# A transformer block on one core: the loop over the middle batch entries written out

### What does this kernel compute?

```python
qkv = x @ Wqkv + bqkv                       # 16 heads of size 16
scores = einsum('bhid,bhjd->bhij', q, k) / 4 + alibi_causal_bias
attn = softmax(scores) @ v
x = layernorm(x + attn @ Wo + bo)
wu, wg, wd = ternary_quant(W_up), ternary_quant(W_gate), ternary_quant(W_down)
h = silu(x @ wu.T) * (x @ wg.T)             # 1024 wide
x = layernorm(x + h @ wd.T)
```

### What does the change do?

The hardware loop becomes a Python `range`, so the body of the list LOOP_ORDER is emitted five times on each of the five engines, with `it` as an integer 2 to 6. Wait values and addresses are then constants. The same steps stand in the same order; no branch and no register arithmetic is emitted.

```diff
             for name in ("PRE", "FIRST", "SECOND"):
                 body(name, FROM[name])
-            with eng.Fori(FROM["LOOP"], FROM["SEVENTH"]) as it:
+            for it in range(FROM["LOOP"], FROM["SEVENTH"]):
                 body("LOOP", it)
             for name in ("SEVENTH", "LAST"):
                 body(name, FROM[name])
```

### What did one profiled run look like?

How to read it: one execution, slowest core, us unless ns; L and a number is a source line. 1 busy time by engine, 2 the same in 40 slices (tenths; PEclk the granted TensorE clock), 3 DMA queues, 4 the chain that set the end, 5 groups by cost and what they waited for, 6 DMA issues and landing times.

```text
span 617.0 us, 13024 instructions
## 1 busy us (share of the span) xinstructions
PE 587.3 (95%) x4080; PEld 349.6 (57%) x4080; DVE 494.2 (80%) x1258; ACT 319.1 (52%) x593; POOL 299.8 (49%) x504
## 2 busy tenths in 40 slices
PE   8889788999999999999999999999999999999995
PEld 7544354654656555664556546574556646446674
DVE  5488968996799859988599877989599877993766
ACT  2139514558347645477246644476255653576262
POOL 1315794447275535465175534564265452655234
PEclk9999998999999999999999999999999999999998
DMA  6866706025451083603543063602554053700101
GB/s 182 273 177 225 215 27 178 2 73 151 124 168 38 3 239 110 162 1 109 164 153 87 1 212 113 176 10 67 172 148 125 1 177 96 201 6 3 36 1 35
DMA packets 47724, 68.49 MB, mean 111 GB/s; under 512 B 4857, under 2 KB 43641, under 8 KB 44793
## 3 DMA queue, kind: packets, MB, share of 16 engines
q1 hardware_dynamic: 47691, 68.08, 37.3%
HBM read 38.44 MB, written 29.36 MB: 110 GB/s over the span
## 4 chain that ended last, share of the span: by engine, by line
PE 76%; DVE 6%; ACT 5%; POOL 5%; DMA 4%; issue 4%; SPq 1%; POOLq 0%; DVEq 0%
PE ring L699 16%; PE max_bank L614 10%; PE acc L648 9%; PE ring L636 9%; PE acc L716 7%; PE ring L591 7%; PE ring L672 4%; ACT probs L776 4%; PE ring L598 4%; DMA k_stack<-k_slots 2%; PE max_bank L619 2%; PE ring L656 2%; POOL probs L1046 2%; PE ring L685 1%; POOL tern_down L1089 1%
## 5 line engine op out<-in xcount | busy, mean ns | idle before, releaser
L776 ACT ACTIVATE probs<-ring 128x512 f32<-128x512 f32 x320 | 170.6, 605 | 45.8 <-PE ring L636 44.2
L1046 POOL TENSOR_SCALAR_AFFINE_SELECT probs<-probs 128x256 f32<-128x256 f32 (+1 forms) x320 | 121.1, 404 | 127.9 <-ACT probs L776 127.2
L900 DVE CUSTOM_DVE_ANT_0 max_bank<-max_bank,causal_wide 128x384 f32<-128x384 f32 (+1 forms) x256 | 157.1, 637 | 14.1 <-PE max_bank L614 10.9
L614 PE MATMUL max_bank<-k_stack,q_stack 112*128 112x384 bf16 (+3 forms) x512 | 122.2, 301 | 6.2 <-DVE neg_max L900 2.1
L1082 POOL TENSOR_TENSOR hidden_lo<-hidden,hidden_hi 128x512 f16<-128x512 f32 (+1 forms) x72 | 75.2, 1050 | 63.4 <-ACT hidden_hi L807 63.1
L636 PE MATMUL ring<-q_stack,k_stack 114*128 114x512 bf16 (+3 forms) x512 | 103.6, 300 | 1.4 <-DVE attn L925 0.5
L795 ACT ACTIVATE gating<-ring,tanh_scale 128x512 f32<-128x512 f32 (+1 forms) x72 | 45.9, 639 | 74.1 <-PE ring L699 74.1
L648 PE MATMUL acc<-probs,v_ones 128*32 128x512 f32 (+3 forms) x1024 | 79.9, 437 | 2.8 <-POOL probs L1046 2.8
L614 PEld LDWEIGHTS max_bank<-k_stack,q_stack 112*128 112x128 bf16 x512 | 46.2, 98 | 52.2 <-DVE neg_max L900 13.5
L904 DVE TENSOR_REDUCE neg_max<-max_bank 128x2 f32<-128x512 f32 (+1 forms) x96 | 63.8, 686 | 11.5 <-PE max_bank L619 9.7
L636 PEld LDWEIGHTS ring<-q_stack,k_stack 114*128 114x128 bf16 x512 | 44.6, 97 | 49.3 <-issue 17.4
(11 more groups left out here) (109 smaller groups left out, 882.4 us busy)
## 6 DMA issues: line engine op xcount, KB each, us to landing
q_stack<-qk_scratch SPq DMA_DIRECT2D x15, 768.0 KB, 6.2
k_stack<-k_slots SPq DMA_DIRECT2D x15, 768.0 KB, 7.6
qk_scratch<-qk_parts SPq DMA_DIRECT2D x16, 384.0 KB, 3.1
k_slots<-qk_parts SPq DMA_DIRECT2D x16, 384.0 KB, 2.6
xin<-x_dram SPq DMA_DIRECT2D x8, 512.0 KB, 3.5
qk_scratch<-qk_parts SPq DMA_DIRECT2D x16, 256.0 KB, 3.0
k_slots<-qk_parts SPq DMA_DIRECT2D x16, 256.0 KB, 2.3
res<-x_dram SPq DMA_DIRECT2D x8, 512.0 KB, 3.5
```

What stands on the lines that cost most here:

```text
L614: mm = pe.matmul(max_bank[k][:, width * i:width * (i + 1)], q_stack[0:MAX_ROW, 4 * g + h, P * tile:P * (tile + 1)], k_stack[0:MAX_ROW, 4 * ...
L776: rg.drained(act.activation(probs[:, g % 2, n, :], rg.bank(step)[:, :], ACT.Exp), step)
L900: dve.tensor_tensor_reduce(scores, scores, causal_wide[:, SEQ - width:SEQ], -1.0, LOWEST_START, ALU.add, ALU.min, neg_max[:, g, first_col: ...
L1046: return pool.affine_select(out=v, in_=v, compare_op=ALU.is_ge, fill=0.0, base=0, pattern=([[0, blocks]] if blocks > 1 else []) + [[1, P]] ...
```

### What were the times without the change?

| what | before |
|---|---|
| median of three runs | 618.66 us |
| span of the profiled execution | 617.0 us |
| busy: TensorE (PE) | 587.3 us, 95% |
| busy: VectorE (DVE) | 494.2 us, 80% |
| busy: ScalarE (ACT) | 319.1 us, 52% |
| busy: GpSimd (POOL) | 299.8 us, 49% |
| instructions counted | 13024 |
| share of the chain that ended last | PE 76%, DVE 6%, ACT 5%, POOL 5%, DMA 4%, issue 4% |
| DMA queues that carry instructions | 17 packets, 0.28 MB, and 16 packets, 0.13 MB |

### What happened to the run time?

Run time went up by 0.56%.

The written-out kernel is slower: median 623.24 us over 12 executions (618.96 to 626.49) against 619.1 us for the kernel before (12 executions, 617.27 to 621.83). The ratio is 1.0056, with a 95% interval of 1.0031 to 1.0081, so 1.9 to 5.0 us are lost.

What follows compares the result with a forecast made beforehand. The prediction took TensorE to bound the loop. From the measured 618.66 us it took off 2.0 us of register work over five iterations and about 0.3 us for hand-overs, giving 616.3 us, range 613.0 to 619.6 us.

Steps and rivals of the forecast that it cites:

- That TensorE bounds the loop: In the five looped iterations, TensorE was said to be busy 69.89 to 70.01 us of 70.63 to 70.70 us each.
- the turn of the loop costs nothing: At 302.45 us, the new iteration's first projection was said to follow the old one's output projection on TensorE without a gap.
- The branch itself has nothing to give back: At the turn between looped iterations, removing the branch was said to save TensorE nothing.
- The register term: Register arithmetic ahead of waits, mainly at GpSimd's masks: 0.4 us saved an iteration, 2.0 for five, plus 0.3 for VectorE hand-overs.
- The gap with register work between two of GpSimd's masks: The chain's gap with the L448 entries, 292.59 to 292.98 us, 0.39 us long, taken as removable in each iteration.
- The 1.64 us for five masks in the second iteration: GpSimd's masks in the written-out second iteration, set against 2.40 us in the loop: a surplus of at most 0.76 us.
- The way to the other side: Fetching five body copies stalls an engine about 1 us in each of four added copies: about 620.5 us; slower, chance 0.13.
- the evidence taken against it: The second iteration, already straight-line code, showed 1.64 us for the same five masks and no stop of about 1 us.

### Why was the prediction wrong?

The prediction was 616.3 us, faster by 2.3 us. Measured were 623.24 us against 619.1 us, slower by 0.56% (0.31 to 0.81%). Two steps failed: the fetch of the longer code, which the sum left at nothing, and the register work, which it put at 2.3 us.

**That TensorE bounds the loop, and that the turn of the loop costs nothing: right.** All looped iterations of the kernel before take 70.4 to 70.7 us with TensorE busy 69.8 to 70.0 us, and no gap stands at the turn from one to the next.

**"The branch itself has nothing to give back": right, but the loop was read only for what it costs, not for what it saves.** This is the step that failed. The two traces of the kernel before show no instruction packet from about 305 to 520 us and one in the 80 us before: after its first pass the body is run again almost without being fetched. Written out, the code is fetched all the way, 16 more packets of 16 KB for TensorE and 13 of 8 KB for the other engines, each in flight for 0.3 to 1.9 us. At 417 us of the changed kernel fifteen of the sixteen packet pairs of a small transfer had been moved by 417.65 us and the last pair started at 418.54 us, as an instruction packet of 1.17 us ended; the landing took 3.39 us instead of 1.7, and TensorE waited 0.24 us for it. More was lost on a larger path: the store of parts of K to DRAM took 3.85 us instead of 1.95 with an instruction packet beside it, so the read back came late, and TensorE was 0.36 us later at its second group of projections in the third iteration; 0.43 and 0.60 us in two iterations of a second trace. The loop's five iterations took 354.12 and 355.02 us in two traces of the changed kernel, 353.36 and 353.12 us in two of the kernel before, and TensorE waits for transfers there only in the changed one.

**The main cause of the loss is thus that written-out code has to be fetched beside data that TensorE waits for.** With TensorE's loop alone written out the kernel took 621.77 us against 619.59; with the other four engines' alone 620.82; with all five 623.44. TensorE's half, with 2.5 times the added bytes, has the larger loss (2.2 against 1.2 us; the smaller is not clear of zero by itself, and in its one trace no added packet is seen to cost time). In the two traces of the changed kernel, ten of the 80 small transfers of the loop had a packet of 16 KB in flight while their data moved, and landed in 2.1 to 3.4 us; the other 70 landed within 1.94 us. That a long packet does this without carrying code was seen in the looped kernel, by adding 20 transfers of one row each: with 16382 bytes, one packet of about 0.96 us, it took 627.88 us and the small transfers landed in 2.01 us in the median; with 62 bytes 625.69 us and 1.73 us. How much of the 2.2 us is the packet's length and how much its bytes is not shown: 16 KB added in packets of 1 KB made 1.3 us over 64 bytes, without making the landings later. The Trainium skill (DMA: Bandwidth & Descriptors, "Queues, rings and completion order") says that each DMA engine goes round its queues and changes from one to the next only at the end of a packet. By that rule a short transfer can stand behind one instruction packet on one engine; the packet records of this trace agree, with 0.9 us for the sixteenth pair of packets.

**The register term, 0.4 us an iteration for five and 0.3 us more in all: about 0.1 us an iteration at most.** The three iterations of the changed kernel's first trace that are not lengthened take 70.60 to 70.72 us, those before 70.65 to 70.70 us. With all engines but TensorE written out, four of the five take 70.54 to 70.59 us. The gap with register work between two of GpSimd's masks was there, but the five masks took 2.32 us instead of 2.40 when it was gone. They come in step with ScalarE's last seven exponentials, which took 3.57 us before and 3.65 us after; that these pace them is read from the order, not tested. The 1.64 us for five masks in the second iteration came from another order of steps, with the exponentials ready earlier, and were no measure of register work.

**The way to the other side was named, at 620.5 us with a chance of 0.13, and was the nearest to what came.** It said that fetching the longer code stalls an engine for about 1 us in each added copy. It had the fetch and its sign. It had the place wrong: TensorE shows no standstill for code in the written-out kernel's loop, data transfers land late. And the evidence taken against it was misread. That the second iteration, straight-line code, showed no stop says nothing of late landings; it too has fetches, it lies outside the change, and its losses are in both kernels.

The Trainium skill (Runtime: NRT & Kernel Launch, "Instruction fetch mechanics") says that TensorE keeps 128 KiB of instructions, 2048 of them, refilled in blocks of 16 KiB; that straight code hides the refill for the most part; that a branch whose target is not at hand stalls; and that this is one reason why kernels prefer to be unrolled. Its block size agrees with the 16384 bytes of every packet on q8; the packets of code on q14, for the other engines, have 8192 bytes, and there the trace decides. A loop body that stays at hand agrees with the silent 215 us of the kernel before: 16 packets for four added bodies make 64 KB a body, an estimate. With two bodies in the loop, 128 KB by that estimate, the body was fetched again and TensorE stood for 3.60 us at the jump, a stall as the page has it; the kernel took 628.56 us. Its preference for unrolling goes the other way than the measurement here, and the measurement decides: the one-body loop is 1.9 to 5.0 us faster than the written-out code.

**What stays open.** The kept traces of the changed kernel are of its faster executions (spans 617.2 and 620.4 us). In them the five iterations lose 0.8 and 1.7 us, and the stretch after them 0.1 to 0.4 us, against 3.5 to 4.1 us in the medians; where the slower executions lose the rest is not seen. The granted clock spreads the executions of both kernels, but at equal clock the gap stays: with 0.993 or 0.994 the medians are 619.6 and 624.1 us, with 0.995 or more 619.0 and 621.8 us. The first trace also hides some of the loss: its granted clock stayed at full speed in the stretch from 98 to 102 us, where the first trace before had 3.4 us at half, and the iteration around it took 74.3 instead of 75.9 us. The two second traces have the same granted clock, 0.994, and spans of 620.4 and 618.6 us; there the five iterations, 355.02 against 353.12 us, hold the whole difference. How the late K stores and the late small transfers share the loss in the slower executions is open too.

### What carries over to other kernels?

In this kernel a hardware loop whose body was not fetched again was worth more than the absence of branches and registers, 3.5 to 4.1 us in 619, because it kept instruction packets away from transfers that TensorE needs soon. Before a loop is written out, count the packets of the instruction queues per iteration and look for transfers with little slack, a small one or a chain of a store and a read; if they are there, keep the loop short enough that the jump back fetches nothing. Register work on an engine that waits for another one saves little when it goes: here 0.1 us an iteration at most.

### What did the runs show that had not been expected?

- A jump back over two bodies cost TensorE 3.60 us of standstill, during which its granted clock fell to half, for about 6.8 us: together some 7 us in the iteration before the jump and the one behind it (74.83 and 73.59 us instead of 70.7).
- A transfer of one row with 8192 elements goes out as 16 packets, one of 8191 elements as a single packet of 16382 bytes that takes 0.96 us (each beside packets of 4 bytes).
- One more transfer ahead of each of four pairs of small ones, even of 64 bytes, costs the loop about 1.1 us an iteration (71.7 to 71.9 instead of 70.7 us), more than making each of the four one long packet adds to it (0.2 to 0.7 us).
